# W1's last row subtracted on TensorE, constants and splits moved, in a Macaron block with a mixture of experts

**Profile.** The page is one execution under the profiler, slowest core; times in us unless marked ns, Lnnn a source line. Parts: engine busy times, 40 slices in busy tenths (PEclk is TensorE's granted clock), DMA queues, the critical chain, the costliest instruction groups (busy, mean ns, idle before and its releaser), DMA issues.

```text
span 758.7 us, 25552 instructions
## 1 busy us (share of the span) xinstructions
PE 548.8 (72%) x9796; PEld 462.3 (61%) x9812; DVE 540.1 (71%) x1512; ACT 329.1 (43%) x819; POOL 433.6 (57%) x735
## 2 busy tenths in 40 slices
PE   1273089999964778787877788778854799999900
PEld 1263078899963566566666666656643588888900
DVE  7966977677742778777777788777764587777734
ACT  1132044454522556565455545666631445555500
POOL 8677878800115556777666777765466356666620
PEclk9999999999995999999899999999976799999965
DMA  7711135323311000110001111100000343333257
GB/s 236 223 46 53 55 104 167 103 86 89 88 53 32 23 17 20 27 31 27 27 23 31 31 28 30 32 26 13 14 19 23 81 116 101 87 85 86 68 150 199
DMA packets 66459, 52.19 MB, mean 69 GB/s; under 512 B 7493, under 2 KB 58949, under 8 KB 66343
## 3 DMA queue, kind: packets, MB, share of 16 engines
q1 hardware_dynamic: 57704, 32.78, 15.6%
q0 software_dynamic: 8640, 17.78, 7.5%
HBM read 27.38 MB, written 23.15 MB: 67 GB/s over the span
## 4 chain that ended last, share of the span: by engine, by line
PE 46%; POOL 15%; DVE 14%; ACT 14%; issue 7%; DMA 3%; SPq 1%; POOLq 0%; DVEq 0%
POOL dispatch_rows L651 6%; PE psum L1626 5%; PE psum L1648 5%; PE psum L1628 4%; PE psum L1649 4%; PE psum L1647 4%; PE psum L1627 4%; PE psum L1556 3%; PE psum L1591 3%; ACT vbd L823 2%; PE psum L1559 2%; POOL v_root L622 2%; ACT w1f L774 2%; PE psum L1615 2%; PE psum L1563 2%
## 5 line engine op out<-in xcount | busy, mean ns | idle before, releaser
L1277 DVE SCALAR_TENSOR_TENSOR rl<-psum,rh 128x512 f16<-128x512 f32 x156 | 104.6, 690 | 40.8 <-ACT rh L878 40.8
L1649 PE MATMUL psum<-w2h,rl 128*128 x624 | 116.0, 219 | 0.0
L1648 PE MATMUL psum<-w2l,rh 128*128 x624 | 115.9, 219 | 0.0
L878 ACT ACTIVATE rh<-psum 128x512 f16<-128x512 f32 x156 | 93.1, 597 | 49.1 <-PE psum L1628 44.7
L1647 PE MATMUL psum<-w2h,rh 128*128 x624 | 113.2, 219 | 0.0
L709 POOL DMA_INDIRECT result_rows<-ysb,y_row x78 | 74.7, 957 | 51.7 <-DVE ysb L1294 39.2
L1626 PE MATMUL psum<-gh,w1h 128*128 128x256 f16 x312 | 87.1, 279 | 14.0 <-DVE gl L1272 12.1
L651 POOL DMA_INDIRECT dispatch_rows<-xn,slot_i x64 | 64.1, 1002 | 50.4 <-ACT xn L864 37.9
L1627 PE MATMUL psum<-gl,w1h 128*128 128x256 f16 x312 | 86.5, 277 | 0.0
L1628 PE MATMUL psum<-gh,w1l 128*128 128x256 f16 x312 | 86.3, 277 | 0.0
L651 POOL DMA_INDIRECT first_rows<-xn,slot_i x64 | 70.0, 1094 | 23.0 <-issue 18.9
(11 more groups left out here) (264 smaller groups left out, 1438.1 us busy)
## 6 DMA issues: line engine op xcount, KB each, us to landing
xg<-dispatch_rows SPq DMA_DIRECT2D x39, 130.0 KB
xg<-first_rows SPq DMA_DIRECT2D x39, 128.0 KB
expert_rows<-ysb SPq DMA_DIRECT2D x39, 128.0 KB
xn<-result_rows SPq DMA_DIRECT2D x32, 128.0 KB, 2.8
xres<-in_L_attn_x_dram SPq DMA_DIRECT2D x4, 512.0 KB, 6.1
w1f<-in_L_ffn_W_dram SPq DMA_DIRECT2D x1, 2048.0 KB, 8.3
w_last<-in_L_ffn_W_dram SPq DMA_DIRECT2D x1, 2048.0 KB, 14.1
out_dram<-xres SPq DMA_DIRECT2D x4, 512.0 KB, 3.5
```

The costliest lines, as they stand in the source:

```text
L878: nc.scalar.activation(rh[:, u, 2 * h:2 * h + 2, :], z[2 * u + h].rearrange("p (j s) -> p j s", s=SLOT_T), ACT.Relu).then_inc(rh_done, 1)
L1277: nc.vector.scalar_tensor_tensor(out=rl[:, u, 2 * h:2 * h + 2, :].rearrange("p j s -> p (j s)"), in0=z[2 * u + h], scalar=0.0, in1=rh[:, u ...
L1648: nc.tensor.matmul(o, rh[:, u, j, a], wl, start=False, stop=False)
L1649: last = nc.tensor.matmul(o, rl[:, u, j, a], wh, start=False, stop=(j == HC - 1))
```

**Starting point.**

| | us |
|---|---|
| time, median of 3 runs | 763.82 (760.28 to 765.71) |
| the profiled execution's own time | 760.41 |
| its span | 758.7 |
| TensorE matmuls busy in the span | 548.8 (72%) |
| VectorE busy | 540.1 (71%) |
| ScalarE busy | 329.1 (43%) |
| GpSimd busy | 433.6 (57%) |

**Task.**

```python
x = x + 0.5 * _L0_ffn_ref(_layernorm(x), Wr, br, W1, b1, W2, b2)
x = x + _L0_attn_ref(_layernorm(x), Wq, Wk, Wv, Wo)
x = x + 0.5 * _L0_ffn_ref(_layernorm(x), Wr, br, W1, b1, W2, b2)

# _L0_ffn_ref: 8 experts, D = 128, H = 512
logits = xt @ Wr + br
top_vals, top_idx = jax.lax.top_k(logits, 2)
gate = softmax(where(mask of top_idx, logits, -inf))
h = relu(einsum('td,edh->teh', xt, W1) + b1)
y = einsum('teh,ehd->ted', h, W2) + b2
out = einsum('ted,te->td', y, gate)
```

**Change tried.** The subtraction of W1's last row is no longer done by GpSimd in SBUF. TensorE multiplies each expert's 128 x 512 of W1 in fp32 by a matrix `less_last` into two PSUM banks in turn, and both halves are split from PSUM. The broadcast load of the last row goes. b1 is split by itself, and its two halves are put into row 127 of `w1h` and `w1l` by 16 small DMAs. Constants that the first group does not need are made after its normalisation. Attention's constants and masks are made after the last scatter has landed. VectorE places the first group right after `choose`, with the scale of the other groups after it; the low halves are made in pairs of experts between the groups, and the row tables ahead of the third group.

```diff
-        w1_last = sb("w1_last", [P, E, H])
+        less_last = sb("less_last", [P, P])
+        b1f, b1r = sb("b1f", [E, H]), sb("b1r", [E, 2, H], F16)
...
-            sp.dma_start(w1_last[:, :, :], W1[:, D - 1:D, :].rearrange("e o h -> o e h").broadcast_to([P, E, H])
-                         ).then_inc(last_loaded, 16)
+            sp.dma_start(b1f[:, :], b1).then_inc(b1_loaded, 16)
             sp.dma_start(w2f[:, :, :, :], W2.rearrange("e (j p) d -> p e j d", p=P)).then_inc(w2_loaded, 16)
             for k, w in enumerate((Wq, Wk, Wv, Wo)):
                 sp.dma_start(wnat[:, k, :], w).then_inc(weights_loaded, 16)
-            sp.wait_ge(w1_loaded, 16)
-            sp.dma_start(w1f[D - 1:D, :, :], b1[None, :, :]).then_inc(b1_loaded, 16)
+            sp.wait_ge(b1_split, 2)
+            for k, w in enumerate((w1h, w1l)):
+                for e in range(E):
+                    sp.dma_start(w[D - 1:D, e, :], b1r[e:e + 1, k, :]).then_inc(b1_laid, 16)
...
+            for a in (ident, less_last):
+                nc.gpsimd.memset(a[:, :], 0.0).then_inc(filled, 1)
+            for a in (ones16, before):
+                nc.gpsimd.memset(a[:, :], 1.0).then_inc(filled, 1)
+            nc.gpsimd.memset(xn_all[:, :, D - 1:D], 1.0).then_inc(const_done, 1)
...
+            nc.gpsimd.affine_select(out=less_last[:, :], in_=less_last[:, :], compare_op=ALU.not_equal, fill=1.0, base=0,
+                                    pattern=[[-1, P]], channel_multiplier=1).then_inc(filled, 1)
...
+            pool.wait_ge(filled, 5)
+            nc.gpsimd.affine_select(out=less_last[:, :], in_=less_last[:, :], compare_op=ALU.not_equal, fill=-1.0,
+                                    base=1 - P, pattern=[[0, P]], channel_multiplier=1).then_inc(filled, 1)
+            pool.wait_ge(filled, 6)
+            nc.gpsimd.affine_select(out=less_last[:, :], in_=less_last[:, :], compare_op=ALU.not_equal, fill=0.0,
+                                    base=1 - P, pattern=[[1, P]], channel_multiplier=0).then_inc(const_done, 1)
...
+            pool.wait_ge(ln_done, 1)
+            for a, v in ((tri_e, 1.0), (b2hl, 0.0), (no_token, 0.0)):
...
+            def attention_consts():
+
+                for m in range(UNITS[0]):
+                    pool.wait_ge(group_scattered[m], 16 * TOPK * W[0])
...
+                nc.gpsimd.memset(aT[:, :], 0.0).then_inc(masks_chain, 1)
+                nc.gpsimd.memset(vbd[:, :, :, :, :, :], 0.0).then_inc(masks_chain, 1)
+                nc.gpsimd.memset(strip[:, :], 0.0).then_inc(masks_chain, 1)
...
+                nc.gpsimd.memset(held[:, :], 0.0).then_inc(masks_done, 1)
...
-            def less_last_row():
-                pool.wait_ge(w1_loaded, 16)
-                pool.wait_ge(last_loaded, 16)
-                for e in range(E):
-                    nc.gpsimd.tensor_tensor(w1f[0:D - 1, e, :], w1f[0:D - 1, e, :], w1_last[0:D - 1, e, :], ALU.subtract
-                                            ).then_inc(w1_less, 1)
...
-            less_last_row()
             for m in range(UNITS[0]):
                 scatter(0, m, m % 2, 0, TOPK * W[0])
+            attention_consts()
             place_results()
...
-                    if e == 0:
-                        act.wait_ge(b1_loaded, 16)
-                    act.wait_ge(w1_less, e + 1)
-                    nc.scalar.activation(w1h[:, e, :], w1f[:, e, :], ACT.Copy, scale=W1SCALE).then_inc(wh_done, 1)
+                    act.wait_ge(w1_full, e + 1)
+                    nc.scalar.activation(w1h[0:D - 1, e, :], banks[6 + e % 2][0:D - 1, :], ACT.Copy, scale=W1SCALE
+                                         ).then_inc(wh_done, 1)
...
+            act.wait_ge(b1_loaded, 16)
+            nc.scalar.activation(b1r[:, 0, :], b1f[:, :], ACT.Copy, scale=W1SCALE).then_inc(b1_split, 1)
+            nc.scalar.activation(b2r[:, :, :], b2f[:, :, :], ACT.Copy, scale=W2SCALE).then_inc(b2_chain, 1)
             high_weights(range(2))
...
+            def split_b1():
+                dve.wait_ge(b1_split, 1)
+                nc.vector.scalar_tensor_tensor(out=b1r[:, 1, :], in0=b1f[:, :], scalar=W1SCALE, in1=b1r[:, 0, :],
+                                               op0=ALU.mult, op1=ALU.subtract).then_inc(b1_split, 1)
...
-                    nc.vector.scalar_tensor_tensor(out=w1l[:, e, :], in0=w1f[:, e, :], scalar=W1SCALE, in1=w1h[:, e, :],
+                    nc.vector.scalar_tensor_tensor(out=w1l[0:D - 1, e, :], in0=banks[6 + e % 2][0:D - 1, :],
+                                                   scalar=W1SCALE, in1=w1h[0:D - 1, e, :],
...
+            stats_to_variance(rest, 1, later)
             choose(0, 0, 0, logits(0))
-            stats_to_scale(slice(W[0], NT), 1, later)
             place(0)
-            first_norm(1)
-            first_norm(2)
+            variance_to_scale(rest, 1)
+            for m in range(1, UNITS[0]):
+                first_norm(m)
+            gates(0, 0, 0)
+            split_b1()
+            low_weights(range(0, 2))
             choose(0, 1, 1, logits(1))
-            first_norm(3)
+            low_weights(range(2, 4))
             place(1)
-            gates(0, 0, 0)
-            choose(0, 2, 0, logits(2))
-            low_weights(range(0, 1))
-            place(2)
-            gates(0, 1, 1)
-            choose(0, 3, 1, logits(3))
-            low_weights(range(1, 2))
-            place(3)
             tile_table(0, 0)
             tile_table(0, 1)
+            gates(0, 1, 1)
+            choose(0, 2, 0, logits(2))
+            low_weights(range(4, 6))
+            place(2)
             split_b2()
-            low_weights(range(2, E))
             gates(0, 2, 0)
+            choose(0, 3, 1, logits(3))
+            low_weights(range(6, 8))
+            place(3)
             gates(0, 3, 1)
             end_of_rows(0)
             row_signs()
             expert_tiles(0)
+            dve.wait_ge(masks_done, 1)
...
+                    pe.wait_ge(b1_laid, 16 * 2 * E)
+                    pe.wait_ge(more_consts, N_MORE)
...
+            def less_last_row(experts):
+                for e in experts:
+                    if e == 0:
+                        pe.wait_ge(w1_loaded, 16)
+                    if e >= 2:
+                        pe.wait_ge(wl_done, 2 * (e - 2) + 1)
+                    nc.tensor.matmul(banks[6 + e % 2], less_last[:, :], w1f[:, e, :], start=True, stop=True
+                                     ).then_inc(w1_full, 1)
+
             for m in range(UNITS[0]):
                 route_t(0, m, m % 2)
                 route_l(0, m, m % 2, logits(m))
-                if m != 1:
-                    before_it = max(m - 1, 0)
-                    route_p(0, before_it, before_it % 2, banks[2 + before_it % 2])
-            route_p(0, 3, 1, banks[3])
+                if m > 0:
+                    less_last_row(range(2 * m, 2 * m + 2))
+                route_p(0, m, m % 2, banks[2 + m % 2])
+                if m == 0:
+                    less_last_row(range(0, 2))
             turn_weights()
```

More of the change, by code:

```diff
@@ L119, in macaron_kernel @@
         tab_e, tab_row = sb("tab_e", [1, TILES], I32), sb("tab_row", [1, TILES], I32)
-        past, past_w = (w1_last[0:1, :, :].rearrange("p e h -> p (e h)")[:, k * TILES * E:(k + 1) * TILES * E]
-                        .rearrange("p (t e) -> p t e", e=E) for k in range(2))
+        past, past_w = (sb(n, [1, TILES, E]) for n in ("past", "past_w"))
         pad_row = sb("pad_row", [1, E], I32)
@@ L126, in macaron_kernel @@
         y_row = sb("y_row", [P, 2, SH], I32)
-        warm = sb("warm", [P, 1])
+        warm, held = sb("warm", [P, 1]), sb("held", [P, 1])
         mv = sb("mv", [P, 2 * NT_B, 2])
@@ L217, in macaron_kernel @@
         weights_loaded, router_loaded = sem("weights_loaded"), sem("router_loaded")
-        const_done = sem("const_done")
+        const_done, more_consts = sem("const_done"), sem("more_consts")
         filled, warm_set = sem("filled"), sem("warm_set")
         w1_loaded, w2_loaded = sem("w1_loaded"), sem("w2_loaded")
-        last_loaded = sem("last_loaded")
+        b1_split, b1_laid = sem("b1_split"), sem("b1_laid")
         b1_loaded = sem("b1_loaded")
-        w1_less, wh_done, wl_done = sem("w1_less"), sem("wh_done"), sem("wl_done")
+        w1_full, wh_done, wl_done = sem("w1_full"), sem("wh_done"), sem("wl_done")
         wr_done, b2_done = sem("wr_done"), sem("b2_done")
@@ L273, in macaron_kernel @@
         N_WEIGHT_LOADS = 4
-        N_CONSTS = 13
+        N_CONSTS, N_MORE = 6, 10
         taken_reset, ends_done = sem("taken_reset"), sem("ends_done")
@@ L457, in _ @@
             nc.gpsimd.memset(warm[:, :], 0.0).then_inc(warm_set, 1)
-            nc.gpsimd.memset(ident[:, :], 0.0).then_inc(filled, 1)
-            nc.gpsimd.iota(tie[:, :], [[-1, E]], base=E, channel_multiplier=0,
[L460 to L478, removed]
+            for a in (ident, less_last):
[3 more added lines that the diff above has]
```

(109 more changed lines are left out.)

**Estimate beforehand.** It took VectorE's serial routing and splitting before the first expert tile as the bound; about 8.5, 3 and 8 us gave 19.5 us, less 2 us for collisions, 17.5 us net: 746 us, range 738 to 757.

**Effect.** The edit saved 3.2% of the run time.

The changed kernel takes 739.32 us (median of four runs, 735.53 to 742.96); the kernel before took 762.05 us with a fourth run of it beside them. The ratio is 0.9684 (95% interval 0.9643 to 0.9726): 22.7 us faster. The profiled execution took 737.98 us, its span is 736.2 us against 758.7.

The account below looks back on a forecast made before the run.

Parts of the forecast that it names:

- VectorE's serial work sets the start, and an earlier start ends earlier by as much: Before the first expert tile: VectorE's routing and splitting bind until 95.62 us; TensorE is then full for long stretches.
- GpSimd's subtraction stretches about nine of VectorE's operations, some 8.5 us: During GpSimd's 9.87 us subtraction in W1: VectorE's 24-element operations take 1.19 us instead of 0.18; some 8.5 us goes.
- Attention's constants cost about 3 us at the start: At the kernel's start: attention's constants stretch an 8-element VectorE operation to 1.80 us; moving them saves about 3 us.
- Waits for the later groups' logits, about 8 us, are filled: VectorE between groups: waits for second (3.27 us), third and fourth groups' logits get filled by low halves and tables.
- The eight fp32 products run on an idle TensorE: Before the expert tiles: the eight fp32 products that replace the subtraction run while TensorE is idle.
- 2 us off for attention's constants colliding with VectorE's splits: In the tile stage: an estimated 2 us loss, as attention's constants now collide there with VectorE's splits.
- The scatters still stay ahead of the tiles: Before the expert tiles: the first scatter, at 39.17 us, comes some 13 us earlier, ahead of tiles starting near 76 us.
- The three terms: Ahead of the first expert tile: stretching by the subtraction (8.5 us), attention's constants (3 us) and logit waits (8 us).

**Why the prediction was right in its direction and too small.**

The main cause: the first layer's expert tiles start 23.43 us earlier (first product at 72.76 us instead of 96.19), and nearly all of that reaches the end (22.7 us in the measured times). The largest part shown by undoing it is GpSimd's subtraction in W1: with it alone put back the first product came at 85.52 us and the time was 751.03 us, 11.7 more. The start has two chains that must both arrive, VectorE's routing and splitting and the scatters of the second group, and the change shortened both.

The prediction was 746 us (738 to 757), a gain of 17.5 us; measured was 739.32 us. By its steps:

- *VectorE's serial work sets the start, and an earlier start ends earlier by as much.* Right for the kernel before: TensorE waited 8.7 us for the first low half when it had the rows of two tiles. The start moved by 23.43 us, and the last result copy of that layer by 24.70.
- *GpSimd's subtraction stretches about nine of VectorE's operations, some 8.5 us.* Right, with eight operations and not nine: in the trace before they took 1.12 to 1.27 us instead of 0.17 to 0.19, 8.1 us more in all. From the start of the first choice to the second group's normalisation 7.67 us went (11.01 less 3.34); some operations moved ahead of the choice there, and a wait of 1.43 us for the first group's counts came in. Putting the subtraction back brought the 1.19 us operations back and moved VectorE's first low half by 7.7 us.
- *Attention's constants cost about 3 us at the start.* Right: 3.34 us. With all constants put ahead of the scatters again, the first choice came 5.84 us later; one operation alone was held for 3.44 us there, against 1.80 before, with GpSimd's memsets 0.8 us later.
- *Waits for the later groups' logits, about 8 us, are filled.* This term was mis-sized: 12.4 us went instead of 8. From the second group's normalisation to the first low half VectorE needed 56.86 us before and 44.44 after, 12.4 us less. The waits in the trace before were 3.27 us for the second group's logits and 3.42 and 4.35 us for the counts of the second and third groups, 11.04 together, and none is left; for the logits of the third and fourth groups VectorE had not waited. Only the first wait had been read; the others stand in the same timeline. The remaining 1.4 us was not traced further. The low halves between the groups are part of the cause: with the subtraction on GpSimd and all low halves behind the last place, 5.4 us of waits appeared. The rest went although no low half filled it; TensorE's counts right behind the logits, the normalisation of all groups ahead of the second choice and the row tables ahead of the third group are what remains for it. They were not tried one by one.
- *The eight fp32 products run on an idle TensorE.* Right: each pair of them took 3.76 to 3.78 us, and VectorE waited for nothing behind them.
- *2 us off for attention's constants colliding with VectorE's splits.* This step failed. From the first product to the last result copy the tiles took 124.28 us, 1.27 less than before, and 124.68 with those constants moved away. The splits were not held. In the kernel after, the tile view of the low halves (duration in ns: shortest, median, longest) shows:

```profile
L1300 DVE TENSOR_TENSOR gl<-psum,gh x78: 402/424/426, 72.2 to 692.5; 128x256 f16<-128x256 f32 x78
```

  All 78 last between 402 and 426 ns, those beside attention's constants among them. They read one operand from PSUM; the stretched ones have all operands in SBUF.
- *The scatters still stay ahead of the tiles.* Barely: TensorE waited 0.49 us for the second tile's rows. With the first scatter 8.55 us later and nothing else changed, the first product came 8.71 us later and the kernel took 750.64 us. There the gain over the kernel before was 12.6 us (763.25 less 750.64) instead of 22.7. With GpSimd's subtraction put back, too, it is the scatters, not VectorE, that TensorE waited for (5.62 us).

The three terms measured are 3.34 + 7.67 + 12.42 = 23.43 us instead of 19.5; the tile stage gives 1.27 more instead of taking 2, and from the last result copy to the end of the span the profiled execution took 539.16 us against 536.96, 2.2 more. The last difference is left open: the same code took between 536.4 and 541.7 us in the six profiles of this study, and the run with the subtraction on GpSimd was at 536.4.

**What to carry to other kernels.**

Look for every chain that a stage's start waits for: one that has slack before (here 8.7 us) can bind as soon as the other gets shorter, so both have to be moved. Read all waits of an engine over the stretch that a reordering touches; one wait taken as typical gave 8 us for 11. Before charging a move of GpSimd work with contention, look where the operations that it will meet have their operands: the VectorE operations that GpSimd held here had all operands in SBUF, and those with one operand in PSUM were not held in the tile stage (402 to 426 ns).

**What the runs showed of the hardware.**

GpSimd holds some of VectorE's operations and not others. In the timeline before, while one memset ran:

```profile
6.60 2.25 POOL L497 MEMSET vbd<- 128x2592 f32 x1
...
6.80 0.16 DVE L280 TENSOR_TENSOR dif<-stats 128x8 f32<-128x8 f32 x1
...
7.08 1.80 DVE L283 TENSOR_SCALAR mean<-mean 128x8 f32<-128x8 f32 x1
7.16 1.73 DVE L284 TENSOR_TENSOR dif<-dif 128x8 f32<-128x8 f32 x1
```

The TENSOR_TENSOR with two SBUF inputs ran in 0.16 us inside the memset; a TENSOR_SCALAR at 7.08 us was held until the memset ended, and so was what stood behind it on VectorE. Against GpSimd's subtraction, which reads SBUF, operations of both kinds were held in the timeline before:

```profile
26.86 1.17 DVE L283 TENSOR_SCALAR mean<-mean 128x24 f32<-128x24 f32 x1
...
29.30 1.19 DVE L287 SCALAR_TENSOR_TENSOR var<-dif,var 128x24 f32<-128x24 f32 x1
...
32.98 1.20 DVE L299 TENSOR_TENSOR newton<-rstd 128x24 f32<-128x24 f32 x1
```

Each lasted about as long as one of the subtraction's eight pieces (9.87 / 8 = 1.23 us). The Trainium skill, SBUF — State Buffer, section "SBUF: two separate sides", says that the shared port pair is locked for a whole instruction, and that a VectorE operation with two SBUF inputs needs it only against a GpSimd operation that reads SBUF. The two TENSOR_TENSOR operations, 0.16 us inside the memset and 1.20 us beside the subtraction, agree.

The record of TensorE's granted clock and the durations do not always agree. Windows of TensorE alone (length, busy time, granted clock), first before, then after:

```profile
96.20:99.70 3.50, 3.50 (x17) 1.00 0.13 42
```

```profile
29.94:31.20 1.26, 1.10 (x8) 0.97 0.16 52
72.80:75.20 2.40, 2.40 (x12) 0.50 0.53 155
```

In the first and the last window a product of 128x256 in fp16 took the same 0.42 us, and 0.27 us later on in both kernels; so the clock was at its lower level, 1.2 GHz, in both, though before it is recorded as 1.00. Eight transposes took 1.97 us at 40.95 us before, recorded as 1.00 as well, and 1.10 us at 29.94 us after, behind fp32 products that had filled TensorE from 23.31 to 27.07 us. At 42.03 us after, recorded as 0.50, they took 1.95 us, as before. In these rows the lower clock recorded from 32 us on in the kernel after is therefore no loss against before. The Trainium skill, TensorE: Matmul & The Clock Gate, section "Seeing it yourself", warns that the recorded clock events on trn2 can be unreliable; these windows agree.
